# Attention's chunk loops on ScalarE and GpSimd written out, TensorE's loop kept

### What does this kernel compute?

```python
def _L1_gnn_ref(neuron_states, adjacency, Wq, Wk, Wv):
    q = neuron_states @ Wq.T
    k = neuron_states @ Wk.T
    v = neuron_states @ Wv.T
    mask = adjacency.T
    scores = jnp.where(mask, q @ k.T, NEG)
    attn = jax.nn.softmax(scores, axis=1)
    attn = jnp.where(mask, attn, 0.0)
    return attn @ v
...
h = jnp.maximum(_layernorm(x, axis=-1), 0.0)
x = x + _L0_gnn_ref(h, adj, adj, L0_gnn_W1, L0_gnn_b1, L0_gnn_W2, L0_gnn_b2)
h = jnp.maximum(_layernorm(x, axis=-1), 0.0)
x = x + _L1_gnn_ref(h, adj, L1_gnn_Wq, L1_gnn_Wk, L1_gnn_Wv)
```

### What does the change do?

The loop of `pool` and that of `scalar` over the middle chunks become Python loops, so that every chunk's instructions stand in the program with constant offsets and constant semaphore values. TensorE's loop stays as it is.

```diff
@@ pool
-        with pool.Fori(1, NC - 1) as c:
+        for c in range(1, NC - 1):
             for k in range(KT):
                 low(c, k)
@@ scalar
-        with act.Fori(1, NC - 2) as c:
+        for c in range(1, NC - 2):
             chunk(c)
         chunk(NC - 2, more2=False)
         chunk(NC - 1, more=False, more2=False)
```

### What did one profiled run look like?

How to read it: one execution, slowest core, us unless ns; L and a number is a source line. 1 busy time by engine, 2 the same in 40 slices (tenths; PEclk the granted TensorE clock), 3 DMA queues, 4 the chain that set the end, 5 groups by cost and what they waited for, 6 DMA issues and landing times.

```text
span 1160.0 us, 19539 instructions
## 1 busy us (share of the span) xinstructions
PE 1085.5 (94%) x7201; PEld 732.3 (63%) x7201; DVE 906.9 (78%) x1522; ACT 503.4 (43%) x735; POOL 381.9 (33%) x315
## 2 busy tenths in 40 slices
PE   0489899999999999899999999999999999999988
PEld 0377687877454554466766756756756666666667
DVE  8889999999990128887787697687787787787786
ACT  1710312222123132175465475375375465455475
POOL 0201340213201200054354254344344344344344
PEclk9999999999999999999999999999999999999999
DMA  9445444563440101110010020020020020020010
GB/s 222 131 108 144 113 128 119 137 163 92 139 96 20 55 12 53 37 46 19 28 56 28 19 64 27 18 63 27 18 63 27 18 64 26 19 64 28 1 38 19
DMA packets 77140, 74.01 MB, mean 64 GB/s; under 512 B 4881, under 2 KB 71698, under 8 KB 77074
## 3 DMA queue, kind: packets, MB, share of 16 engines
q1 hardware_dynamic: 77074, 73.16, 23.3%
HBM read 47.98 MB, written 8.39 MB: 49 GB/s over the span
## 4 chain that ended last, share of the span: by engine, by line
PE 75%; DVE 14%; issue 5%; ACT 2%; POOL 2%; DMA 1%; SPq 1%; DVEq 0%; POOLq 0%; ACTq 0%
PE banks L1257 22%; PE banks L732 13%; PE banks L1290 9%; PE banks L1294 9%; PE banks L1292 9%; PE banks L746 4%; PE banks L753 4%; DVE small L459 3%; DVE banks L1056 2%; PE banks L802 2%; PE banks L1241 2%; POOL rows_a L394 1%; DVE big L1043 1%; DVE adj_pair L1031 1%; DVE big L488 1%
## 5 line engine op out<-in xcount | busy, mean ns | idle before, releaser
L997 POOL TENSOR_TENSOR small<-small 128x512 f16<-128x512 f32 x246 | 289.1, 1176 | 403.2 <-ACT small L1195 403.2
L1257 PE MATMUL banks<-small,h2t 128*128 128x512 f16 x1536 | 366.2, 379 | 8.4 <-DVE big L1043 6.0
L1187 ACT ACTIVATE small<-small,exp_bias,exp_scale 128x512 f32<-128x512 f32 x256 | 206.5, 810 | 253.4 <-DVE small L1082 253.1
L732 PE MATMUL banks<-big 128*128 128x256 fp8e3 (+1 forms) x1664 | 240.8, 304 | 46.5 <-DVE big L488 46.3
L1290 PE MATMUL banks<-v_hi,small 128*128 128x257 f16 x1016 | 277.4, 273 | 5.3 <-POOL small L997 2.1
L1294 PE MATMUL banks<-v_hi,small 128*128 128x257 f16 x1016 | 277.3, 273 | 0.0
L1292 PE MATMUL banks<-v_lo,small 128*128 128x256 f16 x1016 | 276.9, 273 | 0.0
L1043 DVE SCALAR_TENSOR_TENSOR big<-adj_pair,banks 128x512 f32<-128x512 uint8 x256 | 175.5, 686 | 116.9 <-PE banks L1257 115.5
L1257 PEld LDWEIGHTS banks<-small,h2t 128*128 128x128 f16 x1536 | 148.4, 98 | 153.3 <-DVE big L1043 16.1
L732 PEld LDWEIGHTS banks<-big 128*128 128x128 f16 x1664 | 160.5, 97 | 122.1 <-issue 48.3
L1082 DVE TENSOR_TENSOR small<-big,banks 128x512 f32<-128x512 f32 x256 | 172.0, 680 | 13.8 <-PE banks L1309 13.8
(11 more groups left out here) (127 smaller groups left out, 699.6 us busy)
## 6 DMA issues: line engine op xcount, KB each, us to landing
adj_pair<-in_adj SPq DMA_DIRECT2D x64, 256.0 KB, 2.9
adj_pair<-in_adj SPq DMA_DIRECT2D x22, 512.0 KB, 3.6
small<-adj_pair SPq DMA_DIRECT2D x88, 128.0 KB, 3.5
small<-in_adj SPq DMA_DIRECT2D x10, 512.0 KB, 4.6
small<-small SPq DMA_DIRECT2D x40, 128.0 KB, 3.5
h2t<-in_x SPq DMA_DIRECT2D x8, 512.0 KB, 13.9
rows_a<-in_x SPq DMA_DIRECT2D x8, 512.0 KB, 5.1
x_scratch<-rows_b SPq DMA_DIRECT2D x8, 512.0 KB, 3.9
```

Of the source, the lines that this page charges most:

```text
L732: last = nc.tensor.matmul(res_ps[c % 2][:, h, q], h_j[:, k, s, h * P:(h + 1) * P], chosen, start=(k == 0 and s == 0), stop=(k == KT - 1 an ...
L997: nc.gpsimd.tensor_tensor(p_lo[:, slot, :], p_32[:, slot, :], p_hi[:, slot, :], ALU.subtract)\
L1187: nc.scalar.activation(p_32[:, slot, :], p_32[:, slot, :], ACT.Exp, bias=exp_bias[:, :], scale=exp_scale[:, :])\
L1257: last = nc.tensor.matmul(qk_ps[turn(k) % QK_RING], h2t[:, h, s, k * P:(k + 1) * P], t_q[:, h, u, :], start=(n == 0), stop=(n == 5))
```

### How long did it take before?

| | before |
|---|---|
| time, median of 3 | 1162.12 us |
| profiled execution, its own time | 1161.91 us |
| span of the profile | 1160.0 us, 19539 instructions |
| TensorE busy | 1085.5 us (94%) |
| VectorE busy | 906.9 us (78%) |
| ScalarE busy | 503.4 us (43%) |
| GpSimd busy | 381.9 us (33%) |
| granted clock of TensorE, mean | 0.998 |

### What did the forecast say?

The prediction took TensorE to bound the kernel where the change acts. It subtracted 0.6 us, about a tenth of TensorE's 5.3 us of waiting, from 1162.1 us to get 1161.5 us, within 1158 and 1165 us.

### Did it help?

Change in run time: +0.33%.

| | before | after |
|---|---|---|
| time, median of 7 runs | 1162.22 us | 1166.25 us (1164.89 to 1168.1) |
| ratio to before | | 1.0033, 95% interval 1.0023 to 1.0043 |
| span of the profile (its execution) | 1160.0 us (1161.91) | 1164.1 us (1166.25) |
| instructions | 19539 | 19152 |
| TensorE busy | 1085.5 us | 1086.4 us |

The kernel became slower by about 4 us, 0.33%. 387 instructions fewer are run, ScalarE is as busy as before, and the engine whose busy time grew most is VectorE, by 3.7 us, with as many instructions as before (1522).

A forecast was written before the change was run, and what follows sets the result against it.

The forecast's parts named there:

- TensorE bounds the kernel here: Inside the loops, TensorE is busy 99.22 us in a hundred, against 55.12 for ScalarE and 43.04 for GpSimd.
- Branch and fetching at the edge: Between chunks, loop branches and fetching fall inside idle time, 9.68 us on ScalarE and 10.15 on GpSimd; removal gains nothing.
- ScalarE touches TensorE's waiting only through the buffers that VectorE must wait for: In the burst after an edge, ScalarE affects TensorE's waits for masking only via VectorE's buffers; about 0.6 us gained.
- the 5.3 us that TensorE waited: TensorE's waits for VectorE's masking, 3.8 and 1.5 us in 450 us; about a tenth, 0.6 us, was expected back.
- The strongest way to slower: Late code stalls ScalarE or GpSimd behind six edges, 1.16 us each: 7 us, 1169 us; slower by over 0.2%: chance 0.16.

### Why was the prediction wrong?

The forecast was no change: 1161.5 us, from 1158 to 1165 us, with a chance of 0.16 for slower by over 0.2%. The measured time is 1166.25 us, ratio 1.0033.

The main cause is the order in which two engines reach SBUF, the on-chip memory. With ScalarE's loop written out, an exponential and its rounding follow each other faster: the period of such a pair in the burst behind the edge of a chunk (512 of the 4096 queries) fell from 1.44 us (672.10 to 673.54) to 1.36 us (673.27 to 674.63). GpSimd, which answers ScalarE, therefore began its fifth subtraction of a chunk earlier, and crossed the start of a subtraction of VectorE: from 0.08 us behind it to 0.11 us ahead of it. VectorE's instruction, 128x512 with two inputs in SBUF, then took 1.65 us in place of 0.68, in five chunks. VectorE's masking came 0.85 us later in each, and TensorE, which bounds this part, waited 9.3 us for it in place of 5.3 us (590 to 1040 us). From one edge to the next a chunk takes 89.52 us in place of 88.80; the five chunks together take 3.57 us more, of the 4.0 us measured. The other half microsecond lies ahead of the second chunk's edge; it was not pursued.

The runs that show it: with ScalarE's loop alone written out the kernel took 1166.19 us, and with GpSimd's alone 1161.55 us beside 1162.43 us before; VectorE's subtraction took 1.67 us in the first and 0.68 us in the second. With both written out and nothing changed but the place of VectorE's row additions, so that VectorE came first, it took 0.69 us and the kernel 1159.59 us; with both written out and GpSimd made to wait until VectorE's subtraction was done, 0.69 us and 1157.43 us. These last two runs gain more than the loss, because each takes something else out of VectorE's way besides (the row addition, or the hold on the exclusive-or that follows); that the hold alone is the loss rests on the sum in the trace (0.97 us longer, begun 0.12 us earlier, masking 0.85 us later). No run made VectorE come second with the loops kept.

Point by point:

- *TensorE bounds the kernel here, and ScalarE and GpSimd have half of the time to spare.* Right: 98.50 us of TensorE's work in a hundred after the change.
- *Branch and fetching at the edge lie within a wait of ScalarE (9.68 us) and GpSimd (10.15 us), so removing them gains nothing.* Right: the waits after are 9.68 and 9.99 us, and the first exponential starts 4.25 us after the reduction of the maxima in both kernels.
- *ScalarE touches TensorE's waiting only through the buffers that VectorE must wait for.* This is the step that failed. VectorE did not wait for a buffer at this place; an instruction of its own took longer. So the prediction took the 5.3 us that TensorE waited only as something to win back, and had no term by which it could grow to 9.3 us. ScalarE acts on VectorE by a second road, through the moment at which GpSimd starts, and that road has no semaphore: the profile books it as busy time of VectorE, not as a wait.
- *The strongest way to slower: written-out code arrives late, for 7 us.* Wrong as a mechanism: in the burst where the lateness should have shown, ScalarE's pairs came faster, 1.36 us in place of 1.44, and that was the harm.

The price was there to be read in the kernel before, and the prediction doesn't mention it. In each of the loop's five chunks the trace has VectorE's exclusive-or, which stands right behind the subtraction, at 1.38 us where GpSimd is at work, against 0.42 us elsewhere, and the subtraction itself a mere 0.08 us ahead of GpSimd.

The Trainium skill, on the page "SBUF — State Buffer", section "Who interferes with whom", says that a VectorE instruction with two SBUF inputs contends with a GpSimd instruction that reads SBUF, and that the order of issue decides which of them blocks. The trace agrees: 0.68 us when VectorE starts first, 1.65 to 1.68 us when GpSimd does, by as little as 0.03 us. The Trainium skill has on the same page, section "SBUF: two separate sides", the later one blocked for the whole instruction of the earlier one; the trace agrees about as far: GpSimd's subtraction, begun 0.11 us earlier, ran on for 1.10 us, and VectorE's took 0.97 us longer than alone.

### What carries over to other kernels?

Before an engine is made faster or slower, look at what its successors will run beside: if VectorE and GpSimd both work in SBUF, compare the start times of their instructions in the timeline, and count the order as open where the lead is smaller than the shift that the change can cause. An engine with time to spare can be worth delaying; here a wait of GpSimd for one of VectorE's instructions turned a loss of 0.33% into a gain of 0.39%, and most of that gain came from an instruction of VectorE that had been held in the kernel before as well. Instructions of the same form with two durations (0.42 and 1.38 us) are the sign to look for, since such a hold is booked as busy time and no table of waits names it.

### What did the runs show of the hardware?

- A semaphore value worked out from a loop's register has a price between two dependent instructions of ScalarE. In the kernel before, rounding starts 0.90 to 0.94 us after its exponential's start in the first seven tiles of a chunk (672.10 to 673.01), and 0.83 to 0.85 us in the others of the same loop (684.97 to 685.80); with the loop written out it is 0.83 to 0.86 us throughout. The first seven tiles are those whose rounding waits for a count of the chunk before. That it is register arithmetic which stands there is read from the kernel; the profile doesn't list such instructions.
- A VectorE instruction of one input is held as well: the exclusive-or over 128x512 uint32 took 0.42 us alone or when it started first (by 0.16 us), and 1.37 to 1.38 us when GpSimd's subtraction had started. The subtraction and the exclusive-or of the same chunk were both held after the change, each by one instruction of GpSimd.
- How long VectorE is held follows from what GpSimd's instruction still has to run: it is about 0.14 us less, in all these traces. With 1.13 us left VectorE's split (the subtraction above, 128x512 with two inputs in SBUF) took 0.98 us longer, with 1.10 us left 0.97, with 0.26 us left a row addition took 0.12 us longer, and with 0.11 us or less nothing. GpSimd is held in the same way: in the kernel before, its subtraction that began 0.08 us behind the split took 1.61 us in place of 1.16.
- The masking and the running maximum (L1043, L1056), which have one input in PSUM, took 0.67 to 0.70 us beside GpSimd's work as well as without it.
